# Post-LN decoder layer on one core: TensorE's side step moved between the two exponential groups of a pair

## The chip, the cores and the metric

The kernel runs on one core of a Trainium2 chip. The time is the device time of one execution in microseconds (us), smaller is better. The engines of the core work side by side and wait for each other by semaphores: TensorE (PE, with its weight loads shown apart as PEld), VectorE (DVE), ScalarE (ACT), GpSimd (POOL), and SyncE (SP), whose queue issues most DMAs.

## The reference

```python
# x: (4, 1024, 256), ctx: (4, 77, 256), all float32
x = layernorm(x + attn(x, w_q, w_k, w_v, w_o))      # 16 heads of 16, softmax over 1024 keys
x = layernorm(x + xattn(x, ctx, Wq, bq, Wk, bk, Wv, bv))   # one head of 256, 77 keys
x = layernorm(x + moe(x, gate_w, gate_b, w1, b1, w2, b2))  # 8 experts of 1024, best 2 per token
...
scores = einsum('bqhd,bkhd->bhqk', q, k) * HEAD_DIM ** -0.5
out = einsum('bhqk,bkhd->bqhd', softmax(scores), v)
```

## The kernel before, in words

Self-attention runs over 64 heads (4 batches of 16). A head has 1024 queries and 1024 keys, and its 1024 x 1024 scores are made in 8 tiles of 128 rows. Two tiles are a *pair*, so there are 256 pairs (`PAIRS`), four to a head (`HP`). q and k are each split into three bf16 parts that are stacked along the contraction, so one bf16 matmul gives scores of nearly float32 exactness.

Each tile of scores is made twice. `score_max(n)` (L949, called M below, two matmuls of 512 columns into the two halves of `pa[n % 2]`) makes queries by keys, and VectorE's `maxima(n)` (L1313) reduces it to minus the row maximum. This runs `LEAD` = 8 pairs ahead. The maxima of a head are split into bf16 parts by GpSimd, turned by VectorE (`turn_neg`), stored and loaded again by SP (`store_neg`, `load_rows`) as three more rows of `qs`. `score_exp(n)` (L961, called E) then makes keys by queries less the maximum, in two matmuls into the banks `pb[0]` and `pb[1]`; each waits until ScalarE's `exponentials` (L1122) have read the same bank for the tile before. `sums(p)` (L975, called S) multiplies the exponentials of both tiles of pair p by the values, in column tiles of 32, float32; it is called one pair later. `take_output` (ScalarE, L1129) copies a head's sums once in four pairs.

Everything else of the layer up to the expert network is woven into this loop as *side steps*, one per pair at most, all through the one PSUM bank `px`. A *turn* is eight pairs, and position s of a turn has this side step on TensorE, where the batch and the 128-row tile j call for it (`tile_of` gives j, and `before` = j - 1; the first tile comes `DELAY` = 9 turns late):

- s = 0: project a 128 x 512 group of q or k of the next batch (L826); ScalarE casts it out (`high_part`, L1139), VectorE takes the remainder (`remainder`)
- s = 1: `turn_2`, two transposes (L892); ScalarE copies (`copy_2`, L1151)
- s = 2: `proj` (L862) and `gate` (L899); VectorE adds, takes the logits and the statistics (`add`, `logits`, `measure_1`)
- s = 3: project v (L832); ScalarE copies (`take_v`, L1114); VectorE `norm_1`
- s = 4: `turn_1`, two transposes (L869); ScalarE copies (`copy_1`); VectorE `best`
- s = 5: `score` of the cross-attention (L877, L878); VectorE `cross_max`, then ScalarE `soft` (L1158)
- s = 6: `turn_p`, one transpose (L882); ScalarE copies (`copy_p`, L1165)
- s = 7: `cross` (L886); VectorE `mix` and `measure_2` (L1366 to L1377)

In the first turns s = 4 and s = 6 make nine products of the cross-attention weights instead (`cross_weights`). A side step waits until the step before it has been read out of `px` (`read_by`). On VectorE the readings are in `side_taken(p)`, on ScalarE in `behind(p)`. VectorE also does the routing of tokens to experts there (`positions`, `rows` and others) for batches that are complete. The order on each engine is the order in which its block of the program calls these functions, and each engine works through its own in that order. The expert network (L1017 to L1039) follows the loop.

Of the kernel before, what the change touches and what calls it, by code (L numbers as in the profile page):

```python
# [116 lines left out]
def stream(nc, g):  # L117
# [85 lines left out]
    with ExitStack() as st:  # L203
# [214 lines left out]
        with nc.Block() as block:  # L418
# [404 lines left out]
            def _(pe):  # L823
# [84 lines left out]
                def side(p):  # L908
                    turn, s = divmod(p, TURN)
                    j, before = tile_of(p)  # L910
                    b = next_batch(p)
                    if read_by(p) is None:
                        return
                    earlier = [q for q in range(p) if read_by(q) is not None]
                    if earlier:
                        pe.wait_ge(*read_by(earlier[-1]))
                    if weights_step(p) is not None:
                        cross_weights(weights_step(p))
                    elif s == 0:
                        c, m, which = group(b, turn % TB)  # L920
                        pe.wait_ge(x_next, 32 * (2 * (b - 1) + c + 1))
                        project_qk(px, xs, slice(0, HALF), m, which).then_inc(qk_made, 1)
                    elif s == 1:
                        turn_2(before)
                    elif s == 2:
                        proj(j)
                        if before is not None:
                            gate(before)
                        if ranks_step(p) is not None:
                            ranks(ranks_step(p))  # L930
                    elif s == 3:
                        project_v(px, xs, turn % 4 * P).then_inc(v_made, 1)
                    elif s == 4:
                        turn_1(j)
                    elif s == 5:
                        score(j)
                    elif s == 6:
                        turn_p(j)
                    else:
                        cross(j)  # L940
# [13 lines left out]
                def score_exp(n):  # L954
                    i, t = divmod(n, TB)
                    if t == 0:
                        pe.wait_ge(rows_in[i % RING], 16 * (i // RING + 1))
                    for half in range(2):
                        if n:
                            pe.wait_ge(e_done, 2 * n - 1 + half)  # L960
                        pe.matmul(pb[half][:, :], ks[i % RING][:, t * P:(t + 1) * P],  # L961
                                  qs[i % RING][:, half * HALF:(half + 1) * HALF], start=True, stop=True
                                  ).then_inc(b_done, 1)

                def sums(p):
                    i, s = divmod(p, HP)
                    if s == 0:
                        pe.wait_ge(v_ready, i + 1)
                        if i:
                            pe.wait_ge(o_out, i)  # L970
                    pe.wait_ge(e_done, 4 * p + 4)
                    for n in (2 * p, 2 * p + 1):
                        t = n % TB
                        for j in range(4):
                            mm = pe.matmul(po[32 * j:32 * j + VW, 0:QC], vs[i % 2][:, t, :],  # L975
                                           ex[:, n % 4, j * QC:(j + 1) * QC], start=t == 0, stop=t == TB - 1,
                                           tile_position=(0, 32 * j))
                    mm.then_inc(pv_done, 1)
# [21 lines left out]
                for p in range(PAIRS):  # L1000
                    score_exp(2 * p)
                    if p:
                        sums(p - 1)
                    score_exp(2 * p + 1)
                    if p + LEAD < PAIRS:
                        score_max(2 * (p + LEAD))
                    side(p)
                    if p + LEAD < PAIRS:
                        score_max(2 * (p + LEAD) + 1)
                sums(PAIRS - 1)  # L1010

# [92 lines left out]
            def _(act):  # L1104
# [12 lines left out]
                def exponentials(n):  # L1117
                    for half in range(2):
                        act.wait_ge(b_done, 2 * n + 1 + half)
                        if half == 0 and n >= 4:  # L1120
                            act.wait_ge(pv_done, (n - 4) // 2 + 1)
                        act.activation(ex[:, n % 4, half * HALF:(half + 1) * HALF], pb[half][:, :], ACT.Exp,  # L1122
                                       scale=SCALE).then_inc(e_done, 1)

                def take_output(i):
                    act.wait_ge(pv_done, HP * (i + 1))
                    if i >= 2:
                        act.wait_ge(o_stored[i % 2], 16 * (i // 2))
                    act.copy(o_sb[i % 2][:, :], po[:, 0:QC]).then_inc(o_out, 1)  # L1129
# [31 lines left out]
                def copy_p(j):  # L1161
                    act.wait_ge(p_turned, j + 1)
                    if j:
                        act.wait_ge(crossed, j)
                    act.copy(prT[:, :], px[0:CP, 0:P]).then_inc(p_copied, 1)  # L1165
# [2 lines left out]
                    act.wait_ge(route, routed(b, "gap"))  # L1168
                    act.activation(gap_e[:, :], gap[:, :], ACT.Exp).then_inc(gap_exped, 1)

                def behind(p):

                    turn, s = divmod(p, TURN)
                    j, before = tile_of(p)
                    b = next_batch(p)
                    n = weights_step(p)
                    if n is not None:
                        if n < KD:
                            act.wait_ge(weights_mm, n + 1)
                            act.activation(c_k[:, n, :], px[:, 0:B * C], ACT.Identity, bias=c_bk[:, n:n + 1]  # L1180
                                           ).then_inc(weights_made, 1)
                    elif s == 0 and b:
                        high_part(b, turn % TB)
                    elif s == 1 and before is not None:
                        copy_2(before)
                    elif s == 3 and b:
                        i = turn % TB
                        act.wait_ge(v_made, nth(b, i))
                        if i == 0 and b >= 2:
                            act.wait_ge(v_ready, H * (b - 1))  # L1190
                        take_v(px, b, i, v_done)
                    elif s == 4 and j is not None:
                        copy_1(j)
                    elif s == 6 and j is not None:
                        copy_p(j)
                    if s == 5 and j is not None:
                        soft(j)
                    done, since = divmod(turn - DELAY, TB)
                    if s == 7 and since == 0 and done >= 1:
                        gap_exp(done - 1)  # L1200
# [12 lines left out]
                for p in range(PAIRS):  # L1213
                    exponentials(2 * p)
                    if p and p % HP == 0:
                        take_output(p // HP - 1)
                    exponentials(2 * p + 1)
                    behind(p)
                take_output(NH - 1)
# [58 lines left out]
            def _(dve):  # L1278
# [37 lines left out]
                def turn_neg(i):  # L1316
                    dve.wait_ge(neg_split, 4 * (i + 1))
                    if i >= 2:
                        dve.wait_ge(neg_stored[i % 2], 16 * (i // 2))
                    dve.transpose(neg_turned[i % 2][:, :], neg_parts[i % 2][:, :]).then_inc(neg_t, 1)  # L1320
# [307 lines left out]
                for n in range(2 * LEAD):  # L1628
                    maxima(n)
                    if n == TB + 2:  # L1630
                        turn_neg(0)
                for p in range(PAIRS):
                    if p + LEAD < PAIRS:
                        maxima(2 * (p + LEAD))
                    side_taken(p)
                    if p + LEAD < PAIRS:
                        maxima(2 * (p + LEAD) + 1)
                    i, s = divmod(p, HP)
                    if s == 0 and i + 1 < NH:
                        turn_neg(i + 1)  # L1640
                    n, s = divmod(p, HP * PER)
                    if n and s == HP + 1:
                        reciprocals(n - 1)
                    if p == 8:
                        dve.wait_ge(const_in, 16 * CONSTANTS)
                        dve.wait_ge(spare_set, 1)
                        dve.tensor_copy(spare_rows[:, :, D].bitcast(I32), g.step_c[:, g.col["pads"]][:, NE:NE + SPARE]
                                        ).then_inc(spare_set, 1)
# [153 lines left out]
```

## Time and profile before

| | us |
|---|---|
| three runs, median | 1558.09 (1557.31 to 1560.21) |
| profiled execution, its own time | 1560.21 |
| profiled execution, span | 1558.4 |
| PE busy | 1470.9 (94%) |
| DVE busy | 967.4 (62%) |
| ACT busy | 821.0 (53%) |
| mean granted TensorE clock | 0.975 |

The span runs from the first instruction to the last on the core. Busy is the time in which an engine has at least one instruction recorded. Matmuls overlap and their ends are modelled, so the starts of matmuls tell more of TensorE's pace than the busy time does.

### The profile page before, as it was taken

The page shows a single profiled execution, that of the slowest core. Times are in us where ns is not written, and L with a number is a line of the kernel's source. Part 1 is how long each engine was busy: PE and PEld are TensorE (multiplying, and loading weights), DVE is VectorE, ACT ScalarE, POOL GpSimd, SP SyncE. Part 2 cuts the span into 40 slices and gives each one's busy share as a digit, 9 for nine tenths or more (in the row PEclk, how much of TensorE's full clock was granted, in tenths as well). Part 3 has the DMA queues.
Part 4 walks back from the last instruction along what each step waited for, and adds up shares of the span by engine and source line. Part 5 has one row for each costly group of instructions (what it writes and reads, how often), then busy time and mean ns, then how long its engine had stood idle before and what let it go on. Part 6 is the DMA issues. An engine that isn't in the chain of part 4 may idle for free.

```text
span 1558.4 us, 32241 instructions
## 1 busy us (share of the span) xinstructions
PE 1470.9 (94%) x10682; PEld 928.9 (60%) x10682; DVE 967.4 (62%) x1678; ACT 821.0 (53%) x1966; POOL 388.7 (25%) x677
## 2 busy tenths in 40 slices
PE   7899999999999999999999996998999999999990
PEld 3244443444444444444444445887999999999990
DVE  6677777778888888788888862555332333333326
ACT  3466677776676766676766772332333333333330
POOL 1211121212212214411115211354522122122123
PEclk9799999999999999999999998999999999999995
DMA  5224122324433323322343216223322222222216
GB/s 157 82 64 140 57 83 86 115 88 127 123 103 112 104 78 103 97 79 61 83 124 103 76 36 184 57 66 90 75 50 36 42 35 39 39 36 40 37 22 222
DMA packets 112195, 130.57 MB, mean 84 GB/s; under 512 B 26048, under 2 KB 89808, under 8 KB 111904
## 3 DMA queue, kind: packets, MB, share of 16 engines
q1 hardware_dynamic: 93760, 101.68, 21.9%
q0 software_dynamic: 14000, 19.48, 7.0%
q10 hardware_dynamic: 4272, 7.34, 1.3%
q8 instruction: 89, 1.46, 0.4%
q14 instruction: 74, 0.61, 0.1%
HBM read 76.51 MB, written 51.94 MB: 82 GB/s over the span
## 4 chain that ended last, share of the span: by engine, by line
PE 86%; DVE 5%; DMA 3%; issue 2%; SPq 2%; ACT 1%; POOL 0%; DVEq 0%; POOLq 0%; another core or an unknown queue 0%; ACTq 0%
PE pa L1028 16%; PE pb L961 15%; PE po L975 15%; PE pb L1039 15%; PE pa L949 13%; PE px L826 3%; PE px L862 2%; DVE neg L1313 2%; PE px L832 1%; SPq L435 1%; PE po L1017 1%; ACT w_sb L1122 1%; PE px L899 1%; PE px L877 1%; PE px L878 1%
## 5 line engine op out<-in xcount | busy, mean ns | idle before, releaser
L1313 DVE TENSOR_REDUCE neg<-pa 128x1 f32<-128x1024 f32 x512 | 614.6, 1217 | 141.8 <-PE pa L949 130.8
L1122 ACT ACTIVATE w_sb<-pb 128x512 f32<-128x512 f32 x1024 | 555.9, 595 | 207.0 <-PE pb L961 201.2
L1233 ACT ACTIVATE space<-pa,b1T_sb 128x128 f32<-128x128 f32 x568 | 154.7, 383 | 325.4 <-PE pa L1028 324.6
L961 PE MATMUL pb<-w_sb 99*128 99x512 bf16 x1024 | 314.4, 384 | 9.1 <-ACT w_sb L1122 4.9
L949 PE MATMUL pa<-w_sb 96*128 96x512 bf16 x1024 | 301.6, 385 | 8.1 <-DVE neg L1313 7.3
L1028 PE MATMUL pa<-xgT,attn_t 128*128 128x128 f32 x2272 | 274.3, 279 | 12.7 <-issue 4.9
L1028 PEld LDWEIGHTS pa<-xgT,attn_t 128*128 128x128 f32 x2272 | 271.4, 195 | 17.0 <-issue 8.5
L975 PE MATMUL po<-w_sb,space 128*32 128x256 f32 x4096 | 274.1, 385 | 0.5 <-ACT w_sb L1122 0.5
L1039 PE MATMUL pb<-w_sb,space 128*128 x1136 | 260.1, 380 | 0.0
L1039 PEld LDWEIGHTS pb<-w_sb,space 128*128 128x128 f32 x1136 | 209.5, 191 | 25.0
L1654 DVE COPY attn_t<-w_sb 128x1024 f32 x142 | 99.0, 697 | 171.9 <-PE pa L1028 156.1
L783 POOL DMA_INDIRECT x<-space,y_tag x71 | 110.4, 1554 | 376.7 <-DVE space L1671 307.8
L961 PEld LDWEIGHTS pb<-w_sb 99*128 99x128 bf16 x1024 | 82.2, 97 | 202.2 <-ACT w_sb L1122 140.8
L975 PEld LDWEIGHTS po<-w_sb,space 128*32 128x32 f32 x4096 | 106.8, 109 | 137.5 <-issue 90.2
L949 PEld LDWEIGHTS pa<-w_sb 96*128 96x128 bf16 x1024 | 96.3, 100 | 120.4 <-DVE neg L1313 27.1
L1667 DVE TENSOR_TENSOR space<-pb,b_sb 128x256 f32<-128x256 f32 x71 | 30.2, 425 | 139.2 <-PE pb L1039 132.9
L679 POOL TENSOR_TENSOR neg_parts<-neg,ones 128x8 bf16<-128x8 f32 x64 | 13.1, 205 | 262.8 <-DVE neg L1313 262.8
L714 POOL TENSOR_TENSOR dev_B<-mv_B,eps 128x1 f32<-128x1 f32 x32 | 8.6, 268 | 256.0 <-DVE mv_B L1377 256.0
L826 PE MATMUL px<-w_sb,space 128*128 128x512 f32 x96 | 46.9, 611 | 0.0
L862 PE MATMUL px<-woT_sb,attn_t 128*128 128x256 f32 x128 | 34.2, 390 | 6.0 <-DVE pay L1366 6.0
L723 POOL DMA_INDIRECT x_by_expert<-pay,pos_i x32 | 34.0, 1063 | 14.6 <-issue 10.2
L733 POOL DMA_INDIRECT x_by_expert<-pay,pos_i x32 | 33.9, 1061 | 11.2 <-issue 7.5
(194 smaller groups left out, 986.3 us busy)
## 6 DMA issues: line engine op xcount, KB each, us to landing
xg<-x_by_expert SPq DMA_DIRECT2D x71, 130.0 KB
attention_out<-space SPq DMA_DIRECT2D x64, 128.0 KB
w_sb<-w SPq DMA_DIRECT2D x16, 512.0 KB, 5.0
q_parts<-w_sb SPq DMA_DIRECT2D x48, 128.0 KB
w_sb<-q_parts SPq DMA_DIRECT2D x64, 96.0 KB, 2.5
w_sb<-k_parts SPq DMA_DIRECT2D x64, 96.0 KB, 2.5
k_parts<-w_sb SPq DMA_DIRECT2D x45, 128.0 KB
w_sb<-w SPq DMA_DIRECT2D x5, 1024.0 KB, 8.4
```

What stands on the lines that cost most here:

```text
L783: pool.indirect_dma_start(g.x2_dram, bass.IndirectOffsetOnAxis(y_tag[tile % TAGS][:, 0:1], 0), y[tile % 2], None, bounds_check=Y_ROWS - 1, ...
L826: mm = pe.matmul(out[:, :], w_qk[:, which, k, m * P:(m + 1) * P], x[:, k, cols], start=k == 0, stop=k == KD - 1)
L862: mm = pe.matmul(px[:, 0:D], g.attn_t[:, b % 2, k, t * P:(t + 1) * P], g.woT_sb[:, k, :], start=k == 0, stop=k == KD - 1)
L949: mm = pe.matmul(pa[n % 2][:, half * HALF:(half + 1) * HALF], qs[i % RING][0:STACK, t * P:(t + 1) * P], ks[i % RING][0:STACK, half * HALF: ...
L961: pe.matmul(pb[half][:, :], ks[i % RING][:, t * P:(t + 1) * P], qs[i % RING][:, half * HALF:(half + 1) * HALF], start=True, stop=True).the ...
L975: mm = pe.matmul(po[32 * j:32 * j + VW, 0:QC], vs[i % 2][:, t, :], ex[:, n % 4, j * QC:(j + 1) * QC], start=t == 0, stop=t == TB - 1, tile ...
L1028: mm = pe.matmul(pH[tile % 2][:, f, :], w1_e[:, k, f * P:(f + 1) * P], xgT[tile % 2][:, k, :], start=k == 0, stop=k == KD - 1)
L1039: mm = pe.matmul(pY[tile % 2], hT[tile % 2][:, f, :], g.w2_sb[:, bass.ds(e, 1), f, :].rearrange("p e d -> p (e d)"), start=f == 0, stop=f ...
L1122: act.activation(ex[:, n % 4, half * HALF:(half + 1) * HALF], pb[half][:, :], ACT.Exp, scale=SCALE).then_inc(e_done, 1)
L1233: ins = act.activation(hT[tile % 2][:, f, :], pH[tile % 2][:, f, :], ACT.Relu, bias=g.b1_sb[:, bass.ds(e * FT + f, 1)])
L1313: dve.tensor_reduce(neg[i % 2][:, t:t + 1], pa[n % 2][:, :], AX.X, ALU.max, negate=True).then_inc(max_done, 1)
L1654: dve.tensor_copy(w1_e[:, k], g.w1_sb[:, bass.ds(e, 1), k].rearrange("p e f -> p (e f)")).then_inc(w1_copied, 1)
```

## The change

On TensorE `side(p)` is called ahead of the second `score_exp` of the pair, directly behind `sums(p - 1)`, and the two `score_max` stand together. On ScalarE the copies out of `px` go into a function of their own, `between(p)`, which is called ahead of the second `exponentials` of the pair; `soft` and the exponential of the gap stay behind it. On VectorE `side_taken(p + 1)` is called behind both maxima of pair p, and `side_taken(0)` ahead of the loop.

```diff
@@ TensorE
                     score_exp(2 * p)
                     if p:
                         sums(p - 1)
+                    side(p)
                     score_exp(2 * p + 1)
                     if p + LEAD < PAIRS:
                         score_max(2 * (p + LEAD))
-                    side(p)
-                    if p + LEAD < PAIRS:
                         score_max(2 * (p + LEAD) + 1)
@@ ScalarE
-                def behind(p):
+                def between(p):
...
                     elif s == 6 and j is not None:
                         copy_p(j)
+
+                def behind(p):
+
+                    turn, s = divmod(p, TURN)
+                    j, before = tile_of(p)
                     if s == 5 and j is not None:
                         soft(j)
...
                     exponentials(2 * p)
                     if p and p % HP == 0:
                         take_output(p // HP - 1)
+                    between(p)
                     exponentials(2 * p + 1)
                     behind(p)
@@ VectorE
+                side_taken(0)
                 for p in range(PAIRS):
                     if p + LEAD < PAIRS:
                         maxima(2 * (p + LEAD))
-                    side_taken(p)
-                    if p + LEAD < PAIRS:
                         maxima(2 * (p + LEAD) + 1)
+                    if p + 1 < PAIRS:
+                        side_taken(p + 1)
```

## Rows read from the trace of the kernel before

A row of a timeline gives the start in us, the length in us, the engine, the line, the operation, what it writes and reads, the shapes, and how many instructions of one kind in a row it stands for; in brackets the idle time before them and what ended it. The length of a merged row runs from its first start to its last end.

**Rows 1.** Busy us (and instructions) in a window: PE, PEld, DVE, ACT, POOL, clock, DMA.
```profile
62.00:916.00 854.00, 846.29 (x6602) 383.33 (x6601) 691.87 (x951) 597.53 (x1207) 196.46 (x478) 1.00 0.31 93
```

**Rows 2.** Timeline of PE over the pairs with project and turn_2.
```profile
409.53 0.60 PE L961 MATMUL pb<-w_sb 99*128 99x512 bf16 x2
410.06 1.07 PE L975 MATMUL po<-w_sb,space 128*32 128x256 f32 x16
411.06 0.60 PE L961 MATMUL pb<-w_sb 99*128 99x512 bf16 x2
411.50 0.60 PE L949 MATMUL pa<-w_sb 96*128 96x512 bf16 x2
411.94 1.88 PE L826 MATMUL px<-w_sb,space 128*128 128x512 f32 x4
413.65 0.60 PE L949 MATMUL pa<-w_sb 96*128 96x512 bf16 x2
...
414.62 1.07 PE L975 MATMUL po<-w_sb,space 128*32 128x256 f32 x16
415.62 0.61 PE L961 MATMUL pb<-w_sb 99*128 99x512 bf16 x2
...
416.50 0.38 PE L892 MATMUL px<-ident,pay 128*128 128x128 f32 x2
416.71 0.60 PE L949 MATMUL pa<-w_sb 96*128 96x512 bf16 x2
```

**Rows 3.** Timeline of PE over a pair without a side step.
```profile
217.36 1.07 PE L975 MATMUL po<-w_sb,space 128*32 128x256 f32 x16
218.37 0.60 PE L961 MATMUL pb<-w_sb 99*128 99x512 bf16 x2
218.81 1.03 PE L949 MATMUL pa<-w_sb 96*128 96x512 bf16 x4
219.67 0.65 PE L961 MATMUL pb<-w_sb 99*128 99x512 bf16 x2
220.25 1.07 PE L975 MATMUL po<-w_sb,space 128*32 128x256 f32 x16
```

**Rows 4.** Timeline of ACT in the project pair.
```profile
411.49 1.09 ACT L1122 ACTIVATE w_sb<-pb 128x512 f32<-128x512 f32 x2
413.86 0.59 ACT L1139 CAST w_sb<-px 128x512 bf16<-128x512 f32 x1 [1.28 <-PE px L826]
```

**Rows 5.** Timeline of PE: proj behind E, proj and transposes behind a wait.
```profile
924.02 1.03 PE L862 MATMUL px<-woT_sb,attn_t 128*128 128x256 f32 x4
...
940.90 1.13 PE L862 MATMUL px<-woT_sb,attn_t 128*128 128x256 f32 x4
...
942.54 0.44 PE L892 MATMUL px<-ident,pay 128*128 128x128 f32 x2 [0.30 <-DVE x L1329]
```

**Rows 6.** Timeline of ACT: exponentials directly behind a copy.
```profile
922.08 0.38 ACT L1151 COPY turned_C<-px 128x256 f32<-128x256 f32 x1
922.34 1.12 ACT L1122 ACTIVATE w_sb<-pb 128x512 f32<-128x512 f32 x2
```

**Rows 7.** Waits of PE, 62 to 916 us: total us, times, longest.
```profile
PE pa L949 <- DVE neg L1313: 3.7, 10, 0.6
PE pb L961 <- ACT w_sb L1122: 2.7, 7, 1.0
```

**Rows 8.** Timeline of PE: M that waits for the maxima behind mix.
```profile
729.08 0.60 PE L949 MATMUL pa<-w_sb 96*128 96x512 bf16 x2 [0.37 <-DVE neg L1313]
```

**Rows 9.** Timeline of PE: S in the last eight pairs, around proj and gate.
```profile
922.57 1.07 PE L975 MATMUL po<-w_sb,space 128*32 128x256 f32 x16
...
925.77 1.07 PE L975 MATMUL po<-w_sb,space 128*32 128x256 f32 x16
```

**Rows 10.** Timeline of DVE: mix, and the two maxima behind measure_2.
```profile
410.01 0.47 DVE L1366 SCALAR_TENSOR_TENSOR pay<-px,crec,x 128x256 f32<-128x256 f32 x1
...
411.19 2.32 DVE L1313 TENSOR_REDUCE neg<-pa 128x1 f32<-128x1024 f32 x2
```

**Rows 11.** Timeline of SP's queue: the load of the maxima's rows.
```profile
406.08 0.31 SPq L463 DMA_DIRECT2D w_sb<-minus_maxima  x1
```

## The prediction

> **What bounds the kernel now.** First I read the busy times by stage. The attention loop, 256 pairs of score tiles, fills most of the first 941 us. From 62 to 916 us TensorE is recorded busy for 846 of 854 us and its clock is granted in full; VectorE has 692 us and ScalarE 598 us of work [rows 1]. The order on TensorE can only matter here, so the next view is TensorE's own order of time. For one pair the repeating pattern is: two `score_exp` matmuls (E), sixteen records of `sums` (S), two E, two `score_max` (M), the side step, two M [rows 2]. Records overlap (a 512-column matmul is recorded as 0.38 us, the next starts 0.22 us later), so I count from start to start.
>
> From S to S the pair with the project step takes 414.62 - 410.06 = 4.56 us, of which the side step holds 413.65 - 411.94 = 1.71 us. So a pair costs 2.85 us plus its side step, without any wait. A pair without a side step costs 220.25 - 217.36 = 2.89 us [rows 3]: 0.04 us more, and the reason is to be seen there. Its second E group lasts 0.65 us, not 0.60: its second matmul was late. E starts at 218.37; ScalarE begins 0.43 us after an E (411.06 to 411.49) and needs 1.09 us for the two exponentials [rows 4], so they end at +1.52 us. Four M take TensorE to the next E at +1.30, and its second matmul, which reuses the second bank, wants to start at +1.52. It starts at about +1.56. With the side step between the two M that answer is always in time. This is the point on which the change turns: today the side step stands inside the stretch E, M, M, E, the only one where ScalarE's answer is close; between the two E of one pair lies S, 1.00 us long, with slack.
>
> The waits that TensorE has today are few: 10 on VectorE, 3.7 us, and 7 on ScalarE, 2.7 us [rows 7].
>
> **The change, part by part.** By position in a turn of eight pairs: project (24 times), turn_2 (22), proj and gate (23), project_v (24), turn_1 (23), score (23), turn_p (23), cross (23), and 9 steps for the folded weights: 194 pairs with a side step. No instruction is added; three orders move.
>
> (a) TensorE: the side step goes from between the M to between S and the second E. Every pair then has the stretch E, M, M, E bare. Price 0.04 us by the pair without side step [rows 3], less about 0.01, because the E in front of it no longer follows S. 194 x 0.03 = 5.8 us; ends 0.02 and 0.04, 3.9 and 7.8 us.
>
> (b) The side step now follows S. After S the first matmul starts 0.31 us after S's last start (1.00 less 1.07 - 0.38) instead of 0.22, and its weights are not loaded ahead. For E that costs 0.01 us in its own length (0.61 against 0.60). The side steps load float32 weights, which take longer. Where such a group starts with nothing loaded ahead, four `proj` matmuls last 1.13 us against 1.03, and two transposes 0.44 against 0.38 (416.50) [rows 5, 2]. I take 0.10 us for the 117 side steps with wide float32 weights and the 9 weight steps, 0.05 for the 68 transposes: 12.6 + 3.4 = 16.0 us, less 194 x 0.01 for the E that is relieved: 14.1 us. Ends: 0 (loaded ahead after all) and 16.0. No row shows a float32 step behind S inside the loop; the nearest is the `proj` at 940.90, which is the first work after the last S, and it pays.
> The Trainium skill ("TensorEngine Tiling (Array Packing)", Key Properties) says that changing the tiling mode drains TensorE; S uses 32-column tiles. By that rule the gap stays whoever follows S, and the sum is as here; if the gap came from the change of type, it would vanish and the sum would be about 17 us lower (a rival below).
>
> (c) ScalarE: the copies out of `px` move ahead of the second pair of exponentials. The copy waits for the side step; queued behind it are the exponentials of 2p+1; TensorE's next E waits for those. With X the start of the second E: the project step ends (record) at 413.82, the next matmul starts at 413.65, so the cast starts at X + 0.20 (413.86) and lasts 0.59 [rows 4], to X + 0.79. Behind a copy that ends at 922.46 two exponentials end at 923.46, 1.00 us later [rows 6]. So they end at X + 1.79, not at X + 1.52: 0.27 us late, and E's slack is already nil. 24 x 0.27 = 6.5 us. Behind turn_2, project_v and turn_1 the copy is 0.38 us, ends at X + 0.58, and the exponentials at X + 1.58: 0.06 to 0.07 late; 69 x 0.07 = 4.8 us. turn_p's copy, 0.26 us, ends by X + 0.46 and is covered by the 0.43 us before an exponential can start. Together 11.3 us; ends 0 and, if nothing overlaps (1.09 behind the copy's end), 24 x 0.36 + 69 x 0.15 = 19 us. `soft` stays behind the exponentials and costs nothing: it starts then without a wait for VectorE, and the next exponentials are only due at X + 1.30 + 0.43.
>
> (d) The last eight pairs have no M. There a pair costs 2.89 us because ScalarE is the bound, and the side steps are hidden behind it; only proj and gate show, 925.77 - 922.57 = 3.20 us [rows 9]. Between S and the second E nothing hides them, since the exponentials wait for the E behind. Added: turn_2 0.21, proj and gate 925.77 - 0.53 - 924.02 = 1.22, and, estimated from 0.11 us per 128-column float32 matmul, turn_1 0.2, score 0.7, turn_p 0.1, cross 0.4; less the 0.31 that showed already: 2.5 us. Bounds 1 and 3.
>
> (e) VectorE: `side_taken(p+1)` now stands behind both maxima of p. Queued behind it: the next two maxima (TensorE's M waits for them), the turned maxima and the reciprocals, and behind those SP's store, store_out and load_rows. The longest part is mix and measure_2, 410.01 to 411.19, 1.18 us [rows 10]. M, M adjacent give VectorE the tiles early: the maxima of a pair take 2.32 us against a pair of 2.89 or more, so 0.5 us a pair is free, plus the side step's length. mix starts at X + 0.20, so the maxima start at about X + 1.4 where X + 1.07 was possible; they end 0.3 us later and the next M is due just then. Cost nothing; if the cover is gone, 0.3 us in the 46 pairs with mix or add, 14 us. SP's load of the maxima's rows is issued at 406.08 for an E at 409.53 [rows 11, 2], so a delay of 0.5 us there does not reach TensorE.
> What it removes: the waits of today. In the batches with expert routing on VectorE, cross_max comes late, so `soft` and the exponentials do; and M waits for maxima behind mix (729.08: 0.37 us idle, and the recorded length hides 0.16 more) [rows 8]. 17 waits: 6.4 + 17 x 0.16 = 9.1 us, and some 2 us of second matmuls late behind them. cross_max now has until X + 1.5 to be ready, and mix stands a maximum earlier: I take 10 us back; ends 5 and 11.
>
> Sum: 5.8 + 14.1 + 11.3 + 2.5 - 10 = +23.7 us. The profiled execution took 1560.2 us (span 1558.4, 1.8 around it), the highest of three; the median is 2.1 lower. 1560.2 + 23.7 = 1583.9; against the median 1558.1 I forecast 1582 us, 1.5% slower. The stage from 941 us on is untouched.
>
> **The rivals.** A: TensorE loads the side step's weights ahead, under S. For: it does so everywhere outside S. Against: E behind S, whose wait was over long before, starts with its load exposed. Then 14 us less: 1568 us.
> The Trainium skill ("TensorE: Matmul & The Clock Gate", the table at its head) says that weight loads are pulled ahead of matmuls in flight; by that rule alone it is rival A, 1568 us.
>
> B, the other side: the 0.09 us extra gap after S (0.31 against 0.22) belongs to the change from float32 to bf16, and the side step, float32 too, closes it; its weights are then loaded ahead as well. 194 x 0.09 = 17 us and 14 us less: 1551 us. Against: M to L826 and L826 to M change the type without any gap (411.50 to 411.94 is 0.44, two matmuls) [rows 2]. It decides once (a), (b) and (c) together fall below 7.5 / 194 = 0.04 us a pair, when the waits removed outweigh them.
>
> C: VectorE becomes late for M, as bounded in (e): 1582 + 14 = 1596 us. For: less slack at mix and add. Against: 692 of 854 us busy only.
>
> D: nothing measurable: the loads are hidden and half of (a) and (c) too: 1568 - 8.5 = 1559.5 us.
>
> **How the numbers follow.** Forecast 0.66, A 0.12, B 0.08, C 0.07, D 0.07. Its own bounds give 1572 to 1592; the range takes in A and leaves out B, D and most of C: 1563 to 1592. A time within 0.2% (3.1 us) of before can't be told from no change. Faster is B, 0.08; same is D, 0.07; slower the rest, 0.85.
>
> **What would show it.** In the profile after: pair without side step unchanged at 2.89 us; turn_2's pair 3.06 before, now about 3.2, project's 4.56, now about 4.95; the second E group longer than 0.60 us in most pairs, with waits on ScalarE; the first side matmul recorded longer (about 0.48) behind S. In the project pairs L961 waits on ScalarE with idle time, and M waits on VectorE less than the 10 times of before. Wrong would be: pairs at 2.85 plus side step with shorter gaps after S (B), M waiting for maxima in the pairs of mix (C), or side steps that wait for VectorE's reads of `px`.

## The result and the profile after

The changed kernel takes 1583.22 us (median of 5 runs, 1580.02 to 1586.06) against 1558.09 us: ratio 1.0162, 95% interval 1.015 to 1.0173. It is slower, by 25.1 us; the forecast was 1582. The profiled execution took 1585.09 us with a span of 1583.3, 24.9 us more than before on both counts.

The attention loop carries it. The last S starts at 967.95 us, 28.05 us later than before; what follows it takes 615.3 us instead of 618.5. First the window of [rows 1] and then the waits of TensorE in the loop, after:

```profile
62.00:916.00 854.00, 849.91 (x6405) 369.56 (x6398) 660.15 (x908) 577.92 (x1169) 194.58 (x466) 1.00 0.31 92
```
```profile
PE pb L961 <- ACT w_sb L1121: 0.5, 2, 0.3
```

The fields are the length of the window, the busy time and count of PE, PEld, DVE, ACT and POOL, the granted clock, the DMA share and GB/s. In the same 854 us TensorE gets 197 records fewer done, and VectorE and ScalarE are less busy: no work was added, the loop is spread over more time. The ten waits of M on VectorE [rows 7] are gone. Of waits on ScalarE almost nothing is listed, though they are now in nearly every pair: a 512-column matmul is recorded as 0.38 us and the next can start 0.22 us after it, so a wait shorter than 0.16 us leaves no gap. The timeline of PE over the project pair, the turn_2 pair and the start of the next shows them; it answers to [rows 2] and [rows 5]:

```profile
420.95 1.07 PE L975 MATMUL po<-w_sb,space 128*32 128x256 f32 x16
421.95 1.98 PE L826 MATMUL px<-w_sb,space 128*128 128x512 f32 x4
423.77 0.60 PE L961 MATMUL pb<-w_sb 99*128 99x512 bf16 x2
424.21 1.03 PE L949 MATMUL pa<-w_sb 96*128 96x512 bf16 x4
425.12 0.88 PE L961 MATMUL pb<-w_sb 99*128 99x512 bf16 x2
425.93 1.07 PE L975 MATMUL po<-w_sb,space 128*32 128x256 f32 x16
426.93 0.44 PE L892 MATMUL px<-ident,pay 128*128 128x128 f32 x2
427.20 0.60 PE L961 MATMUL pb<-w_sb 99*128 99x512 bf16 x2
427.64 1.03 PE L949 MATMUL pa<-w_sb 96*128 96x512 bf16 x4
428.50 0.71 PE L961 MATMUL pb<-w_sb 99*128 99x512 bf16 x2
429.14 1.07 PE L975 MATMUL po<-w_sb,space 128*32 128x256 f32 x16
430.14 1.13 PE L862 MATMUL px<-woT_sb,attn_t 128*128 128x256 f32 x4
431.11 0.51 PE L899 MATMUL px<-gate_w_sb,turned_C 128*128 128x8 f32 x4
431.47 0.59 PE L961 MATMUL pb<-w_sb 99*128 99x512 bf16 x2
431.90 1.03 PE L949 MATMUL pa<-w_sb 96*128 96x512 bf16 x4
432.77 0.65 PE L961 MATMUL pb<-w_sb 99*128 99x512 bf16 x2
```

Three things are to be seen. The side step behind S is longer in its own record: 1.98 us for 1.88, 0.44 for 0.38, 1.13 for 1.03. The E in front of S is longer than 0.60: 0.88 in the pair with the project step, 0.71 in turn_2's, 0.65 where no copy stands ahead of the exponentials. And S is followed at 1.00 us (421.95 - 420.95, 426.93 - 425.93) by float32 steps just as it was by the bf16 E [rows 2].

That the side step's longer record comes from its weights is to be seen on PEld. The first row is from before, the second from E2 below, where the record keeps its old length, the third from after:

```profile
411.72 0.41 PEld L826 LDWEIGHTS px<-w_sb,space 128*128 128x128 f32 x2
```
```profile
411.22 0.35 PEld L826 LDWEIGHTS px<-w_sb,space 128*128 128x128 f32 x2
```
```profile
421.95 0.30 PEld L826 LDWEIGHTS px<-w_sb,space 128*128 128x128 f32 x2 [0.41 <-issue]
```

The first load starts 0.22 us ahead of its matmul (411.72 for 411.94) before, 0.16 us ahead in E2 (411.22 for 411.38), and together with it after (421.95). It is so in all 23 project steps of the loop behind the first S, to 0.01 us.

ScalarE in the project pair, against [rows 4]: the cast starts 0.21 us behind the start of the second E (423.77), and the exponentials follow it.

```profile
423.98 0.59 ACT L1138 CAST w_sb<-px 128x512 bf16<-128x512 f32 x1 [1.51 <-PE px L826]
424.46 2.17 ACT L1121 ACTIVATE w_sb<-pb 128x512 f32<-128x512 f32 x4
427.40 0.37 ACT L1150 COPY turned_C<-px 128x256 f32<-128x256 f32 x1 [0.77 <-PE px L892]
427.67 1.10 ACT L1121 ACTIVATE w_sb<-pb 128x512 f32<-128x512 f32 x2
```

The loop is so regular that the time from the start of one S to the next, by position in the turn, tells nearly all. The table has the usual value in turns 10 to 23, in which all steps are present, in us, before, after, and for the experiments below (E2's are assigned to the pair that holds the side step).

| pair | before | after | E1 | E2 | E3 | E4 | E5 |
|---|---|---|---|---|---|---|---|
| project | 4.56 | 4.97 | 4.70 | 4.61 | 4.95 | 4.56 | 4.97 |
| turn_2 | 3.06 | 3.21 | 4.12 | 3.11 | 3.84 | 3.41 | 3.40 |
| proj, gate | 4.06 | 4.21 | 4.21 | 4.10 | 4.06 | 4.06 | 4.20 |
| project_v | 3.70 | 3.91 | 3.85 | 3.75 | 3.90 | 3.70 | 3.91 |
| turn_1 | 3.06 | 3.22 | 3.15 | 3.11 | 3.06 | 3.06 | 3.21 |
| score | 3.72 | 3.86 | 3.86 | 3.66 | 3.72 | 3.72 | 3.86 |
| turn_p | 2.95 | 3.03 | 3.03 | 3.18 | 2.95 | 2.95 | 3.66 |
| cross | 3.27 | 3.42 | 3.41 | 3.32 | 3.27 | 3.27 | 3.41 |
| no side step | 2.89 | 2.89 | 2.89 | 2.89 | 2.89 | 2.89 | 2.89 |

### The profile page after: what moved, and what is told of

It reads as the page before. It is cut to its first block, busy times and chain, and to the rows that moved or that the text cites. A ratio compares the mean times of both kernels' runs of the same rounds, so it can differ in the third digit from the quotient of the medians.

```text
span 1583.3 us, 32241 instructions
## 1 busy us (share of the span) xinstructions
PE 1499.1 (95%) x10682; PEld 924.8 (58%) x10682; DVE 959.0 (61%) x1678; ACT 821.2 (52%) x1966; POOL 389.8 (25%) x677
## 4 chain that ended last, share of the span: by engine, by line
PE 87%; DMA 3%; ACT 3%; DVE 2%; issue 2%; SPq 2%; POOL 0%; DVEq 0%; POOLq 0%; ACTq 0%
PE po L975 16%; PE pa L1027 15%; PE pb L961 15%; PE pb L1038 15%; PE pa L949 12%; PE px L826 3%; ACT w_sb L1121 2%; PE px L862 2%; PE px L832 2%; PE px L886 1%; PE px L877 1%; SPq L435 1%; PE po L1016 1%; PE px L899 1%; PE px L892 1%
## 5 line engine op out<-in xcount | busy, mean ns | idle before, releaser
L1318 DVE TENSOR_REDUCE neg<-pa 128x1 f32<-128x1024 f32 x512 | 600.9, 1215 | 99.8 <-PE pa L949 90.1
L961 PE MATMUL pb<-w_sb 99*128 99x512 bf16 x1024 | 329.6, 384 | 10.4 <-ACT w_sb L1121 4.1
L949 PE MATMUL pa<-w_sb 96*128 96x512 bf16 x1024 | 270.1, 383 | 4.6 <-DVE neg L1318 4.0
L961 PEld LDWEIGHTS pb<-w_sb 99*128 99x128 bf16 x1024 | 93.3, 100 | 200.1 <-ACT w_sb L1121 141.6
L783 POOL DMA_INDIRECT x<-space,y_tag x71 | 110.3, 1553 | 377.0 <-DVE space L1677 307.9
L1302 DVE TENSOR_TENSOR w_sb<-px,w_sb 128x512 f32<-128x512 f32 x24 | 16.6, 692 | 44.4 <-ACT w_sb L1138 44.4
L733 POOL DMA_INDIRECT x_by_expert<-pay,pos_i x32 | 33.9, 1058 | 11.2 <-issue 7.6
```

Of the source, the lines that this page charges most:

```text
L783: pool.indirect_dma_start(g.x2_dram, bass.IndirectOffsetOnAxis(y_tag[tile % TAGS][:, 0:1], 0), y[tile % 2], None, bounds_check=Y_ROWS - 1, ...
L949: mm = pe.matmul(pa[n % 2][:, half * HALF:(half + 1) * HALF], qs[i % RING][0:STACK, t * P:(t + 1) * P], ks[i % RING][0:STACK, half * HALF: ...
L1318: dve.tensor_reduce(neg[i % 2][:, t:t + 1], pa[n % 2][:, :], AX.X, ALU.max, negate=True).then_inc(max_done, 1)
```

## The experiments

Each time is set against runs of the kernel before on the same chip; their median was 1560.44 us for E1 to E4 and 1558.79 for E5 and C1 to C3, so the ratio is the number to compare.

**E1: ScalarE's copies back behind the exponentials** (changed kernel, one part undone)

```diff
-                    between(p)
                     exponentials(2 * p + 1)
+                    between(p)
                     behind(p)
```


> The changed kernel with one part undone: ScalarE's copies out of px stand behind the second pair of exponentials again. Theory (the copies delay the exponentials, and TensorE's next E waits for them: 11.3 us in the prediction's sum): 1583.2 - 11.3 = about 1572 us. The project pair, 4.97 us from S to S in the changed kernel, falls by 0.27 to 4.70, turn_2's from 3.21 to 3.15, and the pair of score (no copy moved) stays at 3.86. Rival (TensorE pays only for the bare stretch and for the weights behind S, the copies are covered): 1583 us and the pairs unchanged.

Measured: 1600.36 us, ratio 1.0252 (1.0234 to 1.027), slower than the changed kernel, where 1572 us was expected and 1583 by the rival: both missed the total. What the theory said of the pairs holds: project falls by exactly the 0.27 expected, turn_1 from 3.22 to 3.15, turn_2 from 3.21 to 3.15 in the last batch, where no project step stands in front of it, and score stays. But the pair behind a project step goes to some 4.1 us in all turns up to 23, with a turn_2 or without: 1.1 to 1.2 us more in turns 0 to 9, 0.90 in turns 10 to 23, 24.7 us in sum. The two timelines show why, VectorE and ScalarE first:

```profile
434.45 0.59 ACT L1138 CAST w_sb<-px 128x512 bf16<-128x512 f32 x1
...
435.07 0.69 DVE L1302 TENSOR_TENSOR w_sb<-px,w_sb 128x512 f32<-128x512 f32 x1 [2.61 <-ACT w_sb L1138]
435.68 2.35 DVE L1318 TENSOR_REDUCE neg<-pa 128x1 f32<-128x1024 f32 x2
```
```profile
436.95 0.60 PE L949 MATMUL pa<-w_sb 96*128 96x512 bf16 x2
438.08 0.61 PE L949 MATMUL pa<-w_sb 96*128 96x512 bf16 x2 [0.53 <-DVE neg L1318]
```

VectorE, which must serve the side step ahead of the maxima, stood idle for 2.61 us until the cast was there; both maxima came late, and M waited for them. So the copy ahead of the exponentials costs 11 us and saves some 25: in the new order of VectorE it is needed. I had counted what it delays and not what it releases.

**E2: the side step ahead of S** (changed kernel, another place; ScalarE's copy also ahead of take_output)

```diff
                     score_exp(2 * p)
+                    side(p)
                     if p:
                         sums(p - 1)
-                    side(p)
```


> The changed kernel with the side step between the first E and S instead of between S and the second E. The side step then follows an E and its weights can be loaded ahead; its copy is done long before the second pair of exponentials is due; the stretch E, M, M, E stays bare. Theory: in pairs whose side step waits for nothing only the price of the bare stretch is left, 0.04 us: project pair 2.89 + 1.71 = 4.60 us (before 4.56, changed 4.97), turn_2 2.89 + 0.21 = 3.10 (before 3.06, changed 3.21). turn_p comes only some 1.3 us behind the E that ScalarE's soft stands behind, so its pair may pay 0.3 us or more. Sum: 1583.2 - 14.1 - 11.3 + 23 x 0.3 = about 1565 us. Rival (the weights of float32 steps are loaded late wherever they stand, or S pays for what stands ahead of it): turn_2's pair stays near 3.2 and the project pair above 4.7, 1575 us or more.

Measured: 1565.6 us, ratio 1.0029 (1.0016 to 1.0043). PE over the project pair and the start of turn_2's:

```profile
411.38 1.88 PE L826 MATMUL px<-w_sb,space 128*128 128x512 f32 x4
413.19 1.07 PE L975 MATMUL po<-w_sb,space 128*32 128x256 f32 x16
414.19 0.60 PE L961 MATMUL pb<-w_sb 99*128 99x512 bf16 x2
414.63 1.03 PE L949 MATMUL pa<-w_sb 96*128 96x512 bf16 x4
415.50 0.65 PE L961 MATMUL pb<-w_sb 99*128 99x512 bf16 x2
415.98 0.38 PE L892 MATMUL px<-ident,pay 128*128 128x128 f32 x2
416.30 1.07 PE L975 MATMUL po<-w_sb,space 128*32 128x256 f32 x16
```

The side steps have their old lengths, 1.88 and 0.38, and the E behind the four M is 0.65: the bare stretch E, M, M, E is all that is left, 0.04 to 0.05 us a pair in six of the eight positions. So the price in the changed kernel's project pair, 4.97 - 4.56 = 0.41 to 0.42 us, splits into 0.05 for the stretch (E2), 0.27 for the copy (E1) and 0.10 for the weights behind S. turn_p's pair pays 0.23 (0.3 was allowed for). score's pair is 0.05 us shorter than before, which was not expected; no run isolates why. The total agrees with the expectation in part by luck: against the changed kernel the pairs of the table fell by some 23 us where the sum had 18.5, and late pairs elsewhere, two of turn 25 above all (1.7 and 1.6 us longer than before), took most of the difference back.

**E3: VectorE's order alone** (kernel before)

```diff
+                side_taken(0)
                 for p in range(PAIRS):
                     if p + LEAD < PAIRS:
                         maxima(2 * (p + LEAD))
-                    side_taken(p)
-                    if p + LEAD < PAIRS:
                         maxima(2 * (p + LEAD) + 1)
+                    if p + 1 < PAIRS:
+                        side_taken(p + 1)
```


> The kernel before with the change on VectorE alone: both maxima of a pair, then side_taken of the next pair, while TensorE and ScalarE keep their order. Theory (VectorE's new order pays only because TensorE's side step stands earlier too): VectorE now waits for a side step that stands between the two M, so both maxima come late and the second M of the next pair waits: about 0.6 us in each of the 24 project pairs and 0.5 to 0.9 in the pairs behind mix and add of the last batch, less some of the waits of the routing turns: 1565 to 1585 us, slower than before. Rival (VectorE's order by itself removes the waits, whatever TensorE does): 1558 - 8 = 1550 us. Second rival (VectorE's order doesn't matter): 1558 us.

Measured: 1594.87 us, ratio 1.0218 (1.0201 to 1.0235), beyond the upper end of the expectation. The waits of PE in the loop:

```profile
PE pa L949 <- DVE neg L1313: 23.4, 63, 0.6
```

Against ten waits before [rows 7]. The mechanism is the expected one, in more pairs and dearer: the pair behind a project step costs 0.95 us more in turns 0 to 9 and 0.78 in turns 10 to 23 (0.6 was expected), which makes 20 us. From turn 10 on, when mix stands in front of it, the project pair itself costs 0.39 us, and project_v's 0.17 to 0.2. In the last batch it is 0.5 behind mix and 0.85 behind add, as expected.

**E4: the side step behind the second E** (E, S, E, side, M, M; ScalarE as before, VectorE in the new order)

```diff
                     score_exp(2 * p + 1)
+                    side(p)
                     if p + LEAD < PAIRS:
                         score_max(2 * (p + LEAD))
-                    side(p)
-                    if p + LEAD < PAIRS:
                         score_max(2 * (p + LEAD) + 1)
```


> Another place for the side step: E, S, E, side, M, M, with ScalarE's old order and VectorE's new one. The side step follows an E (weights loaded ahead), stands in the stretch between ScalarE's answer and the next E, and no copy is ahead of exponentials: none of the three prices of the changed kernel. Theory: pairs at 2.85 us plus the side step again (turn_2 3.06, project 4.56, score 3.72); the waits of the routing turns gone (8 to 10 us back); VectorE has 0.44 us less than in the changed kernel between side step and maxima, so some M wait in the turn_2 pairs behind project (0 to 0.2 us each) and in the last batch: 1550 to 1560 us. Rival (the prices come from M, M standing together, not from where the side step stands): turn_2's pair at 3.2, 1575 us or more.

Measured: 1567.44 us, ratio 1.0047 (1.0031 to 1.0064); above the expected range, below the rival's 1575. Seven of the eight pairs of the table are at their old length to 0.01 us although M and M stand together, so the prices of the changed kernel do hang on the place of the side step. The rest is the pair behind the project step, 0.52 us more in turns 0 to 9 and 0.35 in turns 10 to 23 where 0 to 0.2 was expected, 10.0 us in sum; add in the last batch costs 3.6 us more (M waits behind it), and the pairs from turn_1 to cross give 4.9 us back:

```profile
420.81 0.60 PE L949 MATMUL pa<-w_sb 96*128 96x512 bf16 x2
421.58 0.60 PE L949 MATMUL pa<-w_sb 96*128 96x512 bf16 x2 [0.17 <-DVE neg L1312]
```

**E5: VectorE's old order in the changed kernel**

```diff
-                side_taken(0)
                 for p in range(PAIRS):
                     if p + LEAD < PAIRS:
                         maxima(2 * (p + LEAD))
+                    side_taken(p)
+                    if p + LEAD < PAIRS:
                         maxima(2 * (p + LEAD) + 1)
-                    if p + 1 < PAIRS:
-                        side_taken(p + 1)
```


> The changed kernel with VectorE's part undone: one maximum, side_taken of the same pair, the other maximum; TensorE and ScalarE in the new order. Theory (with the side step early, VectorE has to serve it ahead of the maxima): the second maximum of a pair comes behind the side work. M waits some 0.4 us behind the project pairs and 0.8 behind mix and add of the last batch; cross_max stands behind a maximum, 1 us later than ScalarE's soft could start, so the exponentials behind soft are late and turn_p's pair pays 0.5 to 0.9 us: 1600 to 1625 us. Rival (VectorE's part of the change does nothing, it is far from being the bound): 1583 us, pairs as in the changed kernel.

Measured: 1620.91 us, ratio 1.0395 (1.0379 to 1.0411), inside the expected range. Behind mix and add of the last batch it is the 0.8 us expected, and in turn_p's pair 0.62. Behind the project pairs it is 0.07 to 0.19, not 0.4, and in turns 13, 17 and 21 turn_2 waits up to 1.3 us for VectorE's remainder, 4.0 us in three waits that were not expected. ScalarE in a turn_p pair waits for cross_max, which stands behind a maximum:

```profile
478.88 1.23 DVE L1318 TENSOR_REDUCE neg<-pa 128x1 f32<-128x1024 f32 x1 [0.93 <-PE pa L949]
...
480.02 0.23 DVE L1357 TENSOR_REDUCE cneg<-px 128x1 f32<-128x77 f32 x1
...
480.28 0.33 ACT L1157 ACTIVATE pr<-px,cneg 128x77 f32<-128x77 f32 x1 [0.97 <-DVE cneg L1357]
```

E3 and E5 together: each half of the change without the other costs 34 and 62 us; both together 25. VectorE's order has to follow TensorE's.

**C1, C2, C3: taking back the old waits without the new prices** (kernel before, single positions moved)

```diff
@@ C1, VectorE: cross_max ahead of both maxima
+                    ahead = p % TURN == 5 and tile_of(p)[0] is not None
+                    if ahead:
+                        side_taken(p)
                     if p + LEAD < PAIRS:
                         maxima(2 * (p + LEAD))
-                    side_taken(p)
+                    if not ahead:
+                        side_taken(p)
@@ C2: the same for s in (5, 6), and side(p) likewise ahead of both score_max on TensorE
@@ C3: C2, and VectorE
                     if s == 7 and j is not None:
                         mix(j)
-                        measure_2(j)
...
                         maxima(2 * (p + LEAD) + 1)
+                    if p % TURN == TURN - 1 and tile_of(p)[0] is not None:
+                        measure_2(tile_of(p)[0])
```


> The kernel before with one step of VectorE moved: at s = 5 cross_max stands ahead of both maxima instead of between them; TensorE and ScalarE as before. Theory (the waits of the routing turns come from cross_max behind a late maximum, which holds soft and the exponentials): the extra time in the pairs of score, turn_p and cross in turns 18 to 30, some 4.5 us, goes; VectorE holds the first maximum until the side step is through, with some new waits of M: 1554 to 1560 us. Rival (the routing work itself is too long for VectorE in those pairs, wherever cross_max stands): 1558 us with the same late pairs.

> The kernel before, with the side steps of s = 5 and 6 alone in the order of the run in which the side step stands directly behind the second E (E, S, E, side, M, M, and side_taken ahead of both maxima); all others stay between the two M. That run lost 10 us in the pairs behind project and 3.6 us behind add, and gained 4.9 us in the pairs s = 4 to 7. Theory (prices and gains belong to single positions and add up): the gain without the loss, 1558 - 5 = 1553 us. Rival (what is taken back in one pair comes up as a wait in the next): 1558 us.

> The run before this one in the list, with measure_2 of the cross pair moved behind the second maximum; mix stays where it is. In the last batch, where no project step stands between, M waits 0.5 us in seven turns for a maximum that stands behind mix and measure_2. Theory: measure_2's 0.7 us leave the path of that maximum, 7 x 0.5 = 3.5 us less, about 1550 us. Rival (norm_2 of the next pair then waits for GpSimd, which starts later): no gain over the run before it.

Measured: C1 1557.74 us, ratio 0.9986 (0.9977 to 0.9996); C2 1556.71, 0.9979 (0.9969 to 0.9989); C3 1554.43, 0.9963 (0.995 to 0.9976). C3 is 0.4% faster than the kernel before, so it beats both kernels. C1 and C2 gave less than was expected, 1.6 us of 4.5 and 2.3 of 5 in the loop: the turns with the longest routing work on VectorE stay late (turn_p's pair is 4.3 us in turn 19 in all three), as C1's rival said for them. C3 builds on C2, which ended 3.7 us above its 1553, and so stays 4 us above its own 1550. C3's own step shows at its place: the project position of the last batch falls from 3.38 to 2.89 us in seven turns, 3.4 us, and the waits of M almost vanish:

```profile
PE pa L949 <- DVE neg L1317: 0.8, 2, 0.5
```

The intervals of C2 and C3 overlap, so that C3 is faster than C2 rests on those positions, not on the times.

## Why the prediction was right, and where its steps missed

(a) and (b), the bare stretch and the weights behind S: predicted 5.8 + 14.1 = 19.9 us. From E1, which has these two alone: 0.14 us in pairs with wide float32 weights (4.70 - 4.56, 3.86 - 3.72), 0.09 behind transposes, 0.08 in turn_p's. That is 126 x 0.14 + 45 x 0.09 + 23 x 0.08 = 23.5 us. So this term was 3.6 us too small. The stretch was undersized: 0.03 a pair was taken, E2 shows 0.04 to 0.05. The weights cost the predicted 0.10 and 0.05 within 0.02.

(c), the copies: predicted 0.27 and 0.07 a pair, 11.3 us. E1 against the changed kernel: 0.27 and 0.06, 10.8 us.

(d), the last eight pairs: predicted 2.5 us over the regular price. The pairs of that turn are 3.3 us longer in sum, of which the prices of (a) to (c) are 0.8: 2.5 us.

(e), VectorE: its new order costs next to nothing in the changed kernel, as said, because the side step and its copy stand early (E1 and E3 show what it costs otherwise). No wait of M is listed; the project position of the last batch stays 0.07 us above 2.89. Taken back: the S-to-S times sum to 29.3 us more than before, the prices to 23.5 + 10.8 + 2.5 = 36.8, so 7.5 us came back where 10 were put down, inside the bounds of 5 and 11. Some late pairs of the routing turns stay: turn_p's pair is 3.7 us in turns 27 and 28, score's 4.3 in turns 19 and 20.

Outside these, 4.4 us were not predicted: the first S starts 1.2 us earlier, and the tail behind the last S is 3.2 us shorter. In the chain, the DMA of the last head's sums took 5.32 us against 6.67 and that of the reciprocals 2.12 against 2.71. Over the ten kernels the first S starts anywhere from 57.1 to 60.1 us and the tail takes 615 to 620 us, with no order in it, so no cause is given. The loop alone grew by 29.3 us against 23.7 forecast, 5.6 too little: 3.6 from (a) and (b), 2.5 from (e), less 0.5 from (c). That the total came out within 1.3 us of 1582 is therefore partly luck.

Rival A (weights loaded ahead under S) is out: the first load starts with its matmul (421.95), the side steps behind S are 0.06 to 0.10 us longer, and in E2 none is. The Trainium skill ("TensorE: Matmul & The Clock Gate", the table at its head) has weight loads pulled ahead of matmuls in flight; here that holds behind M (0.22 us ahead) and behind E (0.16), and not behind S (0.00). Rival B (the gap after S belongs to the type) is out: the gap is the same 1.00 us from S's start before float32 and before bf16, as the drain at a change of tiling mode of the Trainium skill ("TensorEngine Tiling (Array Packing)", Key Properties) has it. Rival C did not come up in the changed kernel, but it is real: E1, E3, E4 and E5 all pay it. It was named as a loss of slack at mix and add, and there it is paid in the last batch (0.5 and 0.85 us in E3). The larger part falls behind the project step (20 us of E3, 10 of E4), where VectorE has a norm and a 512-column remainder to do and waits for ScalarE's cast; the prediction did not see this place. Rival D is out by the time.

One sign was wrong: idle time of L961 on ScalarE in the project pairs. The 0.27 us there show as an E that starts 0.05 late and is recorded as 0.88 for 0.65, and only 0.5 us of idle time is listed for the whole loop.

## What to carry to other kernels

On a saturated TensorE, put side work into the stretch in which another engine's answer would otherwise be late, and count from start to start: a wait of 0.04 us that no list of waits shows costs 8 us when it comes 194 times. In this kernel work with float32 weights was dearest directly behind the column tiles of S (0.05 to 0.10 us a step). And when work moves on one engine, the engines that serve it must move with it: ScalarE's or VectorE's part of this change undone alone made it slower still (E1, E5), and VectorE's part done alone was slower than no change (E3).

## What was not expected of the hardware

A float32 group that starts behind the 32-column tiles of S has its first matmul's successor 0.10 us later than usual (0.05 for transposes), while a bf16 group there loses 0.01 us. Its loads are recorded as 0.19 us for float32 weights, 0.14 for the float32 transposes and 0.10 for bf16, and behind S they start with the matmul instead of ahead of it. The gap itself is 0.31 us from the last tile's start for both types. ScalarE's exponentials behind a copy start before the copy has ended (424.46 against 423.98 + 0.59). Without the copy they would have started 0.43 us behind the E, at 424.20, so a copy of 0.59 us delays them, and TensorE, by 0.26 to 0.27 only.
